# Attention with 256-query blocks, three score slots, and the product with V turned so that queries lie on the partitions

**Profiler page.** One profiled execution on the slowest core, in us unless ns is written; L12 is line 12 of the kernel. 1 busy time (PEld: TensorE's weight loads), 2 busy tenths in 40 slices (PEclk: granted clock), 3 DMA queues, 4 the chain that ended last, 5 costly groups with the idle time before them and its releaser, 6 DMA issues.

```text
span 2506.4 us, 34969 instructions; the slowest of 8 cores (2480.8 to 2506.4 us)
## 1 busy us (share of the span) xinstructions
PE 2253.5 (90%) x10896; PEld 927.9 (37%) x10896; DVE 1349.2 (54%) x2184; ACT 1576.4 (63%) x1607; POOL 86.0 (3%) x114
## 2 busy tenths in 40 slices
PE   3698999998999999999769977899999999999998
PEld 2233333333333333333223333344444444444443
DVE  3234444432232333333435569877778777877772
ACT  3387878888788888888748833354544454545440
POOL 0100000001000000000200000000000000000000
PEclk9899999999999999999979998999999999999999
DMA  7351442446112232111584445433433333344322
GB/s 168 42 100 34 82 83 56 84 62 113 32 37 42 41 44 37 29 33 46 113 184 150 146 166 194 149 120 125 152 121 126 120 120 118 121 131 140 110 76 76
DMA packets 221570, 245.86 MB, mean 98 GB/s; under 512 B 145168, under 2 KB 149264, under 8 KB 221392
## 3 DMA queue, kind: packets, MB, share of 16 engines
q1 hardware_dynamic: 143376, 206.88, 26.5%
q0 software_dynamic: 78016, 36.76, 11.8%
HBM read 228.42 MB, written 55.05 MB: 113 GB/s over the span
## 4 chain that ended last, share of the span: by engine, by line
PE 37%; DVE 26%; issue 15%; ACT 12%; DMA 8%; DVEq 1%; ACTq 1%; SPq 0%; POOL 0%; POOLq 0%
PE pO L556 11%; PE pS L538 8%; ACT PT L971 7%; PE pF L464 6%; DVE nf L860 5%; DVE g L858 5%; DVE g L855 5%; ACT g L988 4%; PE pF L471 4%; PE pO L615 4%; DVE nf L881 2%; PE pS L584 2%; DMA rb<-denb 2%; DMA dn<-dena 1%; DMA denb<-dn 1%
## 5 line engine op out<-in xcount | busy, mean ns | idle before, releaser
L971 ACT ACTIVATE PT<-pS,gb 128x1024 bf16<-128x1024 f32 x1024 | 1085.2, 1113 | 253.4 <-PE pS L540 246.8
L584 PE MATMUL pS<-xn,w1s 128*128 128x512 bf16 x2048 | 782.3, 383 | 21.7 <-ACT n L979 10.6
L615 PE MATMUL pO<-w2b,gbuf 128*128 128x512 bf16 x2048 | 735.9, 381 | 8.3 <-DVE gbuf L873 6.1
L556 PE MATMUL pO<-PT,vt 128*65 128x512 bf16 x2048 | 533.5, 383 | 20.4 <-DVE ue L835 19.9
L987 ACT ACTIVATE g<-nf 128x1024 f32<-128x1024 int16 x128 | 135.4, 1058 | 423.4 <-DVE nf L881 423.4
L538 PE MATMUL pS<-qp,kp 64*128 64x512 bf16 x1024 | 355.8, 384 | 48.0 <-ACT PT L971 42.4
L540 PE MATMUL pS<-qp,kp 64*128 64x512 bf16 x1024 | 360.5, 388 | 0.0
L556 PEld LDWEIGHTS pO<-PT,vt 128*65 128x65 bf16 x2048 | 223.5, 112 | 250.7 <-issue 55.3
L584 PEld LDWEIGHTS pS<-xn,w1s 128*128 128x128 bf16 x2048 | 201.8, 99 | 277.2 <-issue 53.1
L615 PEld LDWEIGHTS pO<-w2b,gbuf 128*128 128x128 bf16 x2048 | 200.9, 98 | 245.2 <-issue 14.4
L464 PE MATMUL pF<-xn,wqk 128*128 128x512 bf16 x1024 | 276.9, 383 | 14.1 <-DMA wqk<-wqkv 10.4
(11 more groups left out here) (92 smaller groups left out, 1345.9 us busy)
## 6 DMA issues: line engine op xcount, KB each, us to landing
w1s<-w1d SPq DMA_DIRECT2D x256, 256.0 KB, 4.2
xin<-x1s SPq DMA_DIRECT2D x56, 512.0 KB, 5.8
xin<-x SPq DMA_DIRECT2D x40, 512.0 KB, 5.9
rb<-denb SPq DMA_DIRECT2D x64, 256.0 KB, 3.6
out<-xin SPq DMA_DIRECT2D x32, 512.0 KB, 3.0
x1s<-xin SPq DMA_DIRECT2D x28, 512.0 KB, 3.0
xext<-x SPq DMA_DIRECT2D x16, 512.0 KB, 7.3
wqk<-wqkv POOLq DMA_DIRECT2D x32, 256.0 KB, 6.4
```

Of the source, the lines that this page charges most:

```text
L556: ins = pe.matmul(pO[0:65, a, :], vt[nb][:, kt, (h + a) * 65:(h + a + 1) * 65], PT[:, t % 4, a * 512:(a + 1) * 512], start=(kt == 0), stop ...
L584: ins = pe.matmul(pS[:, k % 2, h * 512:(h + 1) * 512], w1s[:, t % 5, dc, :], xn2[:, b % 2, dc, :], start=(dc == 0), stop=(dc == NDC - 1))
L615: ins = pe.matmul(pO[:, f, :], gbuf[b % 2][:, hm, tt * 128:(tt + 1) * 128], w2b[:, hm, nb * 512:(nb + 1) * 512], start=(hm == 0), stop=(hm ...
L971: sc.activation(PT[:, t % 4, :], pS[:, t % 2, :], AF.Exp, bias=gb[:, g:g + 1], scale=SCALE).then_inc(s_exp, 1)
```

**Old kernel.**

- time, median of 3: 2,509.54 us (2,504.42 to 2,652.88)
- profiled execution, its own time: 2,509.24 us
- span of the slowest core: 2,506.4 us (cores 2,480.8 to 2,506.4)
- PE busy: 2,253.5 us, 90%
- ACT busy: 1,576.4 us, 63%
- DVE busy: 1,349.2 us, 54%
- exponentials, 1,024 of 128 × 1024: 1,085.2 us busy, 253.4 us idle before them
- chain that ended last: PE 37%, DVE 26%, issue 15%, ACT 12%, DMA 8%

**Reference program.**

```python
x = x + attn(layernorm(x))
x = x + ffn(layernorm(x))

def attn(x):
    q, k, v = heads(x @ w_qkv + b_qkv)
    p = softmax((q @ k.T) * 64 ** -0.5)
    return (p @ v) @ w_proj + b_proj

def ffn(x):
    h = round8(x @ w1 + b1)
    h = round8(interp(h, 33 points of gelu on [-4, 4]))
    return round8(h @ w2 + b2)
```

**Patch.** A block has 256 queries. A score tile still has 128 × 1024 numbers: two key tiles, two heads, 256 queries; it is made by four matmuls of 256 columns. Three tiles of scores fit in six banks of PSUM, bank 6 takes the product, and bank 7 is the only one for fill work in the loop (before: two for scores' slots of two banks each, two for the product, two for fill). In the product the exponentials are now the stationary operand and V with its column of ones the moving one: the result has 128 queries on the partitions and 65 columns per head. The sums then lie beside the products; VectorE takes reciprocals and multiplies in place of the way through DRAM. The attention output is transposed on TensorE after each 1,024 queries and stored. A group of the new loop is two tiles of scores, then fill (four matmuls of 512 columns, or one smaller unit), then two tiles of the product of the group before. There are six places for exponentials. The order of the fill work is planned anew.

The diff, cut to its core:

```diff
-QB = 512
+QB = 256
...
-NSTEP = NG * PAIR
+NGRP = NG * PAIR
+NTILE = 2 * NGRP
 NBLK = NG * NQB
+NHALF = 2 * NG
+NPT = 6
+PER = 4
...
+        normed = 0
+        open_key, dc = None, 0
+        for i in range(NGRP):
+            here = self.fill[i]
+            if open_key is None:
+                if due and due[0][0] <= i:
+                    here.append(due.pop(0)[1])
+                elif main and main[0][0] <= i:
+                    u = main.pop(0)[1]
+                    if u[0] == "mm8":
+                        open_key, dc = u[1], 0
+                    else:
+                        here.append(u)
+                        if u[1][2] == 0:
+                            due.append((i + 2, ("gd", ("gd", u[1][1]))))
+            if open_key is not None:
+                here += [("mm", open_key, dc + c) for c in range(PER)]
+                dc += PER
+                if dc == NDC:
+                    key, open_key = open_key, None
+                    if key[:3] == ("q", 15, 3):
+                        side[i + 6].append(("over",))
+                    if key[0] == "pj" and key[3] == 1:
+                        if key[2] + 2 < NTT:
+                            here.append(("pl", 0, key[2] + 2))
+                        if key[2] in (3, 7):
+                            b = key[2] // 4
+                            at = normed = max(i + 3, normed)
+                            side[at].append(("rs2", b))
+                            for j in range(4 * b, 4 * b + 4):
+                                side[at].append(("xl2", j))
+                                side[at + 4].append(("ap2", j))
+                                due.append((at + 5, ("tr", ("t", 32 + j))))
+                                at += 5
+                            normed = at
+            due.sort(key=lambda d: d[0])
+            here += side[i]
+        assert not main and not due and open_key is None and not any(side[NGRP:]), (main, due, side[NGRP:])
...
-        free = [(0, None), (1, None)]
+        free = [(4, None), (5, None), (6, None), (7, None)]
...
+            if at == 1:
+                free = [x for x in free if x[0] == 7]
+                self.head_out = dict(outs)
+            if at == 1 + NGRP:
+                free = [(6, None), *free]
...
-        pS = es.enter_context(nc.psum_tensor("pS", [128, 2, 1024], F32))
-        pO = es.enter_context(nc.psum_tensor("pO", [128, 2, 512], F32))
-        pF = es.enter_context(nc.psum_tensor("pF", [128, 2, 512], F32))
+
+
+        ps = es.enter_context(nc.psum_tensor("ps", [128, 8, 512], F32))
...
-        PT = sb("PT", [128, 4, 1024], BF16, esA)
-        att = sb("att", [128, 4, 512], BF16, esA)
-        ue = sb("ue", [128, 2, 2, 512], F32, esA)
-        rb = sb("rb", [128, 1024], F32, esA)
-        dn = sb("dn", [128, 2, 8], F32, esA)
+        PT = sb("PT", [128, NPT, 2, 2, QB], BF16, esA)
+        att = sb("att", [128, 2, 8, 128], BF16, esA)
+        attT = sb("attT", [128, 2, 8, 128], BF16, esA)
+        rc = sb("rc", [128, 2, 4], F32, esA)
+        sb("apart", [128, 1024], F32, esA)
...
+            def attention_transposes(key):
+                h = key[1]
+                f = fill_bank(key)
+                pt = ps[:, f, :].bitcast(BF16)
+                e.wait_ge(s_norm, 4 * h + 4)
+                for i in range(8):
+                    ins = pe.transpose(pt[:, i * 128:(i + 1) * 128], att[:, h % 2, i, :], identb[:])
+                ins.then_inc(s_fill, 1)
...
-            def scores(n):
-                g, m = divmod(n, PAIR)
-                qb, j = divmod(m, NKT // 2)
-                r = g % 3
+                elif u[0] == "atr":
+                    attention_transposes(u[1])
+
+            def scores(t):
+                g, m = divmod(t, 2 * PAIR)
+                qb, j = divmod(m, 8)
+                r, sl = g % 3, 2 * (t % 3)
                 q = slice(qb * QB, (qb + 1) * QB)
+                e.wait_ge(*out_sem(("q", g, qb // 2)))
+                e.wait_ge(*out_sem(("k", g, j // 2)))
+                if t >= 3:
+                    e.wait_ge(s_exp, t - 2)
                 for i in range(2):
                     kt = 2 * j + i
-                    t = 2 * n + i
-                    sl = t % 2
-                    e.wait_ge(*out_sem(("q", g, qb)))
-                    e.wait_ge(*out_sem(("k", g, kt // 4)))
-                    if t >= 2:
-                        e.wait_ge(s_exp, t - 1)
-                    pe.matmul(pS[:, sl, 0:512], kp[0:64, r, kt * 128:(kt + 1) * 128], qp[0:64, r, q],
-                              start=True, stop=True, skip_group_check=True)
-                    pe.matmul(pS[:, sl, 512:1024], kp[64:128, r, kt * 128:(kt + 1) * 128], qp[64:128, r, q],
-                              start=True, stop=True, skip_group_check=True).then_inc(s_qk, 1)
-
-            def values(n):
-                g, m = divmod(n, PAIR)
-                qb, j = divmod(m, NKT // 2)
+                    k = slice(kt * 128, (kt + 1) * 128)
+                    for a in range(2):
+                        h = slice(64 * a, 64 * a + 64)
+                        ins = pe.matmul(ps[:, sl + a, i * QB:(i + 1) * QB], kp[h, r, k], qp[h, r, q],
+                                        start=True, stop=True, skip_group_check=True)
+                ins.then_inc(s_qk, 1)
+
+            def values(t):
+                g, m = divmod(t, 2 * PAIR)
+                j = m % 8
                 s, p = divmod(g, NPAIR)
                 nb, h = divmod(2 * p, 8)
+                e.wait_ge(s_exp, t + 1)
+                for i in range(2):
+                    e.wait_ge(*out_sem(("v", s, nb, 2 * j + i)))
+                if j == 0 and t > 0:
+                    e.wait_ge(s_norm, t // 8)
                 for i in range(2):
                     kt = 2 * j + i
-                    t = 2 * n + i
-                    e.wait_ge(s_exp, t + 1)
-                    e.wait_ge(*out_sem(("v", s, nb, kt)))
-                    if kt == 0 and n > 0:
-                        e.wait_ge(s_ue, n // 8)
-                    for a in range(2):
-                        ins = pe.matmul(pO[0:65, a, :], vt[nb][:, kt, (h + a) * 65:(h + a + 1) * 65],
-                                        PT[:, t % 4, a * 512:(a + 1) * 512], start=(kt == 0), stop=(kt == NKT - 1),
-                                        skip_group_check=True)
-                    ins.then_inc(s_pv, 1)
+                    for qt in range(2):
+                        for a in range(2):
+                            c = 65 * (2 * qt + a)
+                            ins = pe.matmul(ps[:, 6, c:c + 65], PT[:, t % NPT, a, i, qt * 128:(qt + 1) * 128],
+                                            vt[nb][:, kt, (h + a) * 65:(h + a + 1) * 65],
+                                            start=(kt == 0 and qt == 0 and a == 0),
+                                            stop=(kt == NKT - 1), skip_group_check=True)
+                ins.then_inc(s_pv, 1)
 
             for u in P.head:
                 unit(u)
-            for n in range(NSTEP):
-                for u in P.pre[n]:
-                    unit(u)
-                scores(n)
+            e.wait_ge(s_eva, P.head_out["ACT"])
+            e.wait_ge(s_evd, P.head_out["DVE"])
+            for n in range(NGRP):
+                scores(2 * n)
+                scores(2 * n + 1)
                 for u in P.fill[n]:
                     unit(u)
                 if n > 0:
-                    values(n - 1)
-            values(NSTEP - 1)
+                    values(2 * n - 2)
+                    values(2 * n - 1)
+            values(NTILE - 2)
+            values(NTILE - 1)
...
+                elif key[0] == "at":
+                    h = key[1]
+                    e.wait_ge(s_fill, P.no[key])
+                    if h >= 2:
+                        e.wait_ge(s_at[h % 2], 16 * (h // 2))
+                    ve.tensor_copy(attT[:, h % 2, :, :], ps[:, f, :].bitcast(BF16).rearrange(
+                        "q (c w) -> q c w", w=128)).then_inc(s_evd, 1)
...
-                elif u[0] == "db":
-                    m = u[1]
-                    e.wait_ge(s_dl, 16 * (m + 1))
-                    ve.reciprocal(dn[:, m % 2, :], dn[:, m % 2, :]).then_inc(s_dr, 1)
-                elif u[0] == "mul":
-                    m = u[1]
-                    e.wait_ge(s_rb, 16 * (m + 1))
-                    e.wait_ge(s_ue, m + 1)
-                    if m >= 4:
-                        e.wait_ge(s_at[m % 4], 16 * (m // 4))
-                    ve.tensor_tensor(att[0:64, m % 4, :], ue[0:64, m % 2, 0, :], rb[0:64, 0:512], ALU.mult)
-                    ve.tensor_tensor(att[64:128, m % 4, :], ue[0:64, m % 2, 1, :], rb[0:64, 512:1024],
-                                     ALU.mult).then_inc(s_mul, 1)
 
             def block_out(m):
-                e.wait_ge(s_pv, 16 * (m + 1))
-                if m >= 2:
-                    e.wait_ge(s_mul, m - 1)
-                    e.wait_ge(s_da, 16 * (m - 1))
```

(184 more changed lines are left out.)

42 lines of the change are left out of this document (14 added, 28 removed).

**After the run.** The edit saved 9.7% of the run time.

The changed kernel takes 2,268.6 us (median of 4 runs) against 2,510.7 us in the same comparison: a ratio of 0.9034, 95% interval 0.9001 to 0.9067, or about 242 us less. In some runs, here one of the four (2,404.3 us), the cores of one die are granted a lower clock and take some per cent longer; the ratios and the ranges, here 2,262.0 to 2,269.2 us, leave those out. The forecast was 2,372 us, 138 us less.

What follows compares the result with a forecast made beforehand. TensorE's row of scores, fill and product was taken to keep ScalarE waiting in attention, the two engines nearly level. 2,510 − 178 (2.25 us per group) + 40 given back = 2,372 us, 8 times in 10 within 2,300 to 2,455.

Steps and rivals of the forecast that it cites:

- What bounds the loop: Attention stage: TensorE's scores, fill and product in a row, 2.16 to 2.38 us per group, leave ScalarE idle 224.6 us.
- TensorE's row per group: Attention groups with four fill matmuls: scores, fill, turned product and switch need about 2.2 us of TensorE.
- the switch: Turned product in attention: 0.1 us per group added to the product's 0.66 us.
- The way to slower: Turned product: unhidden weight loads, some 110 ns each, TensorE 3.2 us per group, about 2,820 us; slower by over 2%: 0.07.
- ScalarE's floor: Attention exponentials: ScalarE is busy 2.12 us per group of two tiles, from 2 × 1,012.3 / 955.
- 2.25 us per group: Attention loop after the change, third slot letting ScalarE run ahead: 0.35 × 512 = 178 us off.
- 40 us given back: Attention loop: fill units waiting for VectorE's eviction of the one bank, and projection loads meeting weight-load bursts, 40 us in all.

**Why the forecast had the direction right and the size too small.**

**The main cause of the 242 us.** Two parts act together: the turned product takes 0.60 us of TensorE per group in place of 0.96, and the third score slot lets TensorE write a tile of scores one exponential earlier. With the slot taken back alone the kernel took 2,372.5 us (about 104 us more than the change), with the product laid out as before alone about 2,392 us (124 more), and with both taken back about 2,460 us (194 more). Singly they add up to 228, more than the 194: once one is gone, the other has less left to give. With two slots TensorE and ScalarE wait for each other once per group (2.29 us); with the old product TensorE alone needs 2.38 us; with both parts a four-fill group takes 2.02 us on TensorE, and two exponentials on ScalarE take the same.

**What bounds the loop: right.** The forecast named TensorE's row of scores, fill and product with two slots as the cause of ScalarE's idle time. That idle time fell from 253.4 to 68.8 us.

**TensorE's row per group: right in kind, the first mis-sized term.** The forecast expected the weight loads of the turned product to hide behind its short streams, and they largely do. It took 0.66 us for the product, 0.1 for the switch, 0.58 for the scores and 0.88 for four fill matmuls, about 2.2 us; the timeline shows 0.60 with the switch, 0.55 and 0.87, so 2.02. The way to slower, weight loads in series at 110 ns each, fell with 37.5 ns per matmul. This agrees in direction with the Trainium skill, "TensorE: Matmul & The Clock Gate", section "Weight-path perf modes — Fast Weight Load (FWL) and DoubleRow", which gives about 40 ns per matmul for fp8 matmuls with a small free dimension and without DoubleRow; no run here used fp8.

**ScalarE's floor: the second mis-sized term.** The forecast took 2.12 us per group, the busy time divided by the count. In the kernel before, the exponentials ran in short runs, and each run's busy time carries one full passage through the pipeline, 1.11 us. Without gaps 232 of them took 234.00 us, 1.01 each: 2.02 per group. The timeline of the kernel before had it, one exponential and then two:

```profile
1229.45 1.11 ACT L971 ACTIVATE PT<-pS,gb 128x1024 bf16<-128x1024 f32 x1
1230.82 2.12 ACT L971 ACTIVATE PT<-pS,gb 128x1024 bf16<-128x1024 f32 x2 [0.26 <-PE pS L540]
```

The second of two adds 1.01 us. The Trainium skill, "ScalarE: Activation LUTs", section "What ACT_TABLE_LOAD costs", says that activations back to back overlap by about 93 ns; here it is 1.11 less 1.01, about 0.1 us, and the trace agrees.

**2.25 us per group: the step that failed.** It put a margin above both terms, which were themselves too long: each engine needs 2.02 us. In the stretch from 600 to 800 us of the span, where ScalarE hardly waits, 199 tiles ran, so 2.01 us per group. That difference is 0.24 × 512 = 123 us, more than the 103 us by which the forecast missed.

**40 us given back: too little, which hid part of the miss.** The forecast took the old 2.60 us per group away whole, with the stalls in it, and put in 2.25 from rows without stalls, so it had to charge the stalls anew: 40 us for waits on the one fill bank and on the projection's loads. The whole loop took (1,209.1 − 102.5) / 512 = 2.16 us per group, 0.15 × 512 = 77 us above the clean 2.01; ScalarE's 68.8 us of idle time are most of it, 10.8 of them at the start of the loop. The single bank cost little, 5.4 us; the projection's loads cost 19.3 us, as they did before (21.0). By luck the 37 us missing here offset part of the 123, which leaves 86. The rest of the miss is smaller: about 9 us because the old loop took 2.61 us per group over its whole length, not 2.60, and 14 us in the head and the feed-forward stage, which the forecast put at nothing; in the profiled executions all of it comes to about 108 us.

**The rest of the change, about 48 us.** The kernel with both main parts taken back is still 0.0192 (0.0156 to 0.0229) faster than the one before. In its trace the exponentials start 8 us earlier and their loop is 38 us shorter. TensorE's waits in the loop hint at where: before, 19.6 us for the copies of the product and 15.2 us for the sum of the guard's norms; with both parts taken back, 10.3 us for the multiplication, and no such wait for the guard. The blocks of 256 queries, the even plan of the fill, the sums that no longer go through DRAM, the six places for exponentials and the four fill banks of the head were not tried one by one, so their shares stay open.

**Where the loop stands now.** Half of the turned product left out gave 19 us, exponentials narrower by an eighth gave none (some 8 us in the median of cores 0 to 3), both together 57 us; in the stretch from 600 to 800 us the tiles per 200 us were 201, 200 and 214 against 199. So there the two engines are level, and easing one alone gives little. In the rest of the loop other waits hold it: with both cuts the average group still took 2.06 us, against 1.87 in that stretch.

**What to carry to other kernels.**

Take an engine's floor from its longest run without a gap, or from the difference between two operations together and one, not from busy time over count; a kernel that is late shows only short runs. When two engines hand tiles to each other, sum each engine's row per group and, apart from that, the round trip that the buffer count enforces: taking back the shorter row or the extra buffer alone cost about half of the gain here. Stalls stay in the baseline when a forecast only subtracts what a row loses; when it replaces the measured rate by one added up from rows without stalls, charge them anew and in full: here they were 77 us, where 40 had been charged.

**What the runs showed of the hardware that was not expected.**

A matmul of 65 columns with a fresh 128 by 128 set of weights takes 37.5 ns in a run of 16, less than the 55 ns of a transpose of 128 columns and well below the 98 ns that the trace shows as the length of one such weight load: the loads overlap with each other (16 of them within 0.76 us) as well as with the streams. An exponential of 1,024 columns costs 1.01 us in a run and one of 896 columns 0.91, so an eighth fewer columns saves a tenth.
